# A graph layer on one core: raw segment sums go from PSUM into SBUF, and the aggregate weights are applied once at the end by matmuls on the strided sums

## What was changed

The copy of each window's sum into SBUF and the product with `w_agg` are taken out of the window loop: VectorE adds the raw 65x64 sum from PSUM straight into `sums`, which has 65 rows now. TensorE waits for the add of the window before, since the sum's PSUM bank is read by it. At the end ScalarE's copies and TensorE's transposes are replaced by float32 matmuls, whose stationary operand is the strided view of the sums (65 rows, 125 nodes 100 floats apart) and whose moving operand is `w_agg`. VectorE loads the number of windows and signals TensorE that all are added.

```diff
--- before.py
+++ after.py
@@ -122,9 +122,8 @@
         raw_rstd = sb("raw_rstd", [P, RAW * T])
         msg = sb("msg", [P, 3, T, H + 1])
         hot = sb("hot", [P, T, W])
-        seg = sb("seg", [H + 1, W])
         sums_all = sb("sums_all", [P, N + W])
-        sums = sums_all[0:H, :]
+        sums = sums_all[0:H + 1, :]
         t_all = sums_all[0:NP, 0:NJ * H]
 
         lo_p = sb("lo_p", [P, NCH])
@@ -139,7 +138,7 @@
         base_tab = sb("base_tab", [1, NCH], I32)
         first_tab = sb("first_tab", [1, NCH + 1], I32)
         big = sb("big", [P, UNITS * UNIT * NP])
-        agg_in = big[0:H, :].rearrange("k (u j p) -> k u j p", u=UNITS, j=UNIT)
+        agg_in = sums[:, 0:N].rearrange("k (p j) -> k j p", p=NP)
         raw_sq = big[:, 0:RAW * T * H // 2]
         zero_row = big[0:1, RAW * T * H // 2:RAW * T * H // 2 + NCH]
         raw_h = h_blk[:, 0, 0:T * H]
@@ -158,7 +157,6 @@
         ps_hi = bank(6, 2).rearrange("p (i n) -> p i n", n=P)
         ps_edge = [bank(0), bank(5), bank(6)]
         ps_seg = bank(1)
-        ps_fold = bank(7)
         ps_q = bank(2, 2)
         ps_rawT = bank(4)
         ps_wagg = bank(1)
@@ -191,8 +189,8 @@
 
         idx_ready, u_ready, z_ready, msg_ready = sem("idx_ready"), sem("u_ready"), sem("z_ready"), sem("msg_ready")
         sums_zero = sem("sums_zero")
-        hot_ready, rel_moved, seg_ready, seg_copied, folded, sums_added = (
-            sem("hot_ready"), sem("rel_moved"), sem("seg_ready"), sem("seg_copied"), sem("folded"), sem("sums_added"))
+        hot_ready, rel_moved, seg_ready, sums_added, sums_whole = (
+            sem("hot_ready"), sem("rel_moved"), sem("seg_ready"), sem("sums_added"), sem("sums_whole"))
 
         raw_summed, raw_averaged, raw_centred, raw_squared, raw_var_ready, raw_std_ready, raw_rstd_ready = (
             sem("raw_summed"), sem("raw_averaged"), sem("raw_centred"), sem("raw_squared"), sem("raw_var_ready"),
@@ -200,8 +198,8 @@
         raw_h_ready, raw_turned, raw_copied, raw_z_ready = (
             sem("raw_h_ready"), sem("raw_turned"), sem("raw_copied"), sem("raw_z_ready"))
 
-        agg_copied, upd_ready, y_ready, y_squared, var2_ready, std2_ready, rstd2_ready = (
-            sem("agg_copied"), sem("upd_ready"), sem("y_ready"), sem("y_squared"), sem("var2_ready"),
+        upd_ready, y_ready, y_squared, var2_ready, std2_ready, rstd2_ready = (
+            sem("upd_ready"), sem("y_ready"), sem("y_squared"), sem("var2_ready"),
             sem("std2_ready"), sem("rstd2_ready"))
         normed, shifted, gelu_ready, result_ready = sem("normed"), sem("shifted"), sem("gelu_ready"), sem("result_ready")
         last_shifted, last_result_ready = sem("last_shifted"), sem("last_result_ready")
@@ -473,17 +471,6 @@
                 messages(i, False)
 
 
-            windows = act.value_load(first_tab[0:1, NCH:NCH + 1], min_val=NCH, max_val=1 << 20)
-            act.wait_ge(sums_added, windows)
-            sums_v = sums[:, 0:N].rearrange("k (p j) -> k j p", p=NP)
-
-            def update_copies(i):
-                for u in range(UNITS):
-                    g = i * UNITS + u
-                    if i:
-                        act.wait_ge(upd_ready, g - UNITS + 1)
-                    nc.scalar.copy(agg_in[:, u, :, :], sums_v[:, g * UNIT:(g + 1) * UNIT, :]).then_inc(agg_copied, 1)
-
             def gelu(i):
                 if i < FB - 2:
                     act.wait_ge(shifted, i + 1)
@@ -494,14 +481,11 @@
 
 
 
-            update_copies(0)
             for i in range(FB):
                 act.wait_ge(y_ready, (i + 1) * UNITS)
                 if i:
                     act.wait_ge(var2_ready, i)
                 nc.scalar.activation(sq[:], hq[0:NP, final_cols(i)], ACT.Square).then_inc(y_squared, 1)
-                if i + 1 < FB:
-                    update_copies(i + 1)
                 act.wait_ge(var2_ready, i + 1)
                 js = slice(i * FJ, (i + 1) * FJ)
                 nc.scalar.activation(std[:, js], var[:, js], ACT.Sqrt, bias=eps[0:NP, 1:2],
@@ -610,13 +594,11 @@
                     with pe.Fori(first, end) as w:
                         pe.wait_ge(msg_ready, c + 1)
                         pe.wait_ge(hot_ready, w + 1)
+                        pe.wait_ge(sums_added, w + 1)
                         for t in range(T):
                             last = nc.tensor.matmul(ps_seg[0:H + 1, 0:W], msg[:, place(k), t, :], hot[:, t, :],
                                                     start=(t == 0), stop=(t == T - 1))
                         last.then_inc(seg_ready, 1)
-
-                        pe.wait_ge(seg_copied, w + 1)
-                        nc.tensor.matmul(ps_fold[0:H, 0:W], w_agg[:], seg[:], start=True, stop=True).then_inc(folded, 1)
                     if with_q and k == 1:
                         pe.wait_ge(hT_back, 16 * i + (16 - 16 * RAW))
                         for q in range(PAIRS):
@@ -638,14 +620,14 @@
             def updates(i, first):
                 for u in range(UNITS):
                     g = i * UNITS + u
-                    pe.wait_ge(agg_copied, g + 1)
                     if not first:
                         pe.wait_ge(y_ready, g - UNITS + 1)
                     for j in range(UNIT):
-                        last = nc.tensor.transpose(ps_upd[u][0:NP, j * H:(j + 1) * H], agg_in[:, u, j, :],
-                                                   ident[0:H, 0:H])
+                        last = nc.tensor.matmul(ps_upd[u][0:NP, j * H:(j + 1) * H], agg_in[:, g * UNIT + j, :],
+                                                w_agg[:], start=True, stop=True)
                     last.then_inc(upd_ready, 1)
 
+            pe.wait_ge(sums_whole, 1)
             for i in range(FB):
                 updates(i, not i)
 
@@ -786,9 +768,7 @@
                     skip_runtime_bounds_check_because="the last window starts at or below the highest dst")
                 window = sums[:, bass.ds(start, W)]
                 dve.wait_ge(seg_ready, w + 1)
-                nc.vector.tensor_copy(seg[:], ps_seg[0:H + 1, 0:W]).then_inc(seg_copied, 1)
-                dve.wait_ge(folded, w + 1)
-                nc.vector.tensor_tensor(window, window, ps_fold[0:H, 0:W], ALU.add).then_inc(sums_added, 1)
+                nc.vector.tensor_tensor(window, window, ps_seg[0:H + 1, 0:W], ALU.add).then_inc(sums_added, 1)
 
             def load_base(c):
                 return dve.value_load(base_tab[0:1, bass.ds(c, 1)], min_val=0, max_val=N - 1)
@@ -834,6 +814,7 @@
                         nc.vector.tensor_tensor(by_node(hq[0:NP, cols]), by_node(ps_q[0:NP, 0:BJ * H]),
                                                 over_j(b3_c[:], BJ), ALU.add).then_inc(q_ready, 1)
 
+            dve.sem_inc(sums_added, 1)
             argument(0, 0, 0)
             with dve.Fori(0, RAW) as i:
                 edge_round(i, mixed=True)
@@ -844,6 +825,9 @@
             edge_round(ROUNDS - 1, final=True)
 
 
+            windows = dve.value_load(first_tab[0:1, NCH:NCH + 1], min_val=NCH, max_val=1 << 20)
+            dve.wait_ge(sums_added, windows + 1)
+            dve.sem_inc(sums_whole, 1)
             dve.wait_ge(q_ready, NB)
 
             def add_updates(i):
```

## The program it belongs to

```python
h = jnp.maximum(_layernorm(x, axis=-1), 0.0)
msg = jnp.concatenate([h[src], edge_attr_16], axis=-1)
msg = jax.nn.gelu(msg @ W1 + b1)
msg = msg @ W2 + b2
agg = jax.ops.segment_sum(msg, dst, num_segments=12500)
u = jnp.concatenate([h, agg], axis=-1) @ W3 + b3
u = _layernorm(u, eps=1e-6) * ln_scale + ln_bias
out = x + jax.nn.gelu(u) + h
```

## The kernel as it stood

| | before |
|---|---|
| time, median of 3 | 3993.13 us |
| span of the profiled execution | 3990.4 us (its own time is not listed apart; the three timed runs took 3992.07, 3993.13 and 3999.39 us) |
| busy PE / PEld / DVE / ACT / POOL | 1968.9 / 1348.9 / 1041.9 / 517.8 / 2989.1 us |
| chain that ended last | POOL 71%, issue 26%, everything else 3% |
| granted TensorE clock, 1000 to 3900 us and 3930 to 3991 us | 0.50 of full speed in both |
| last gather issued / last window added / end | 3918.1 / 3925.2 / 3990.4 us |
| VectorE busy from 3930 to the end | 45.10 of 61 us |

### Its profile

One profiled execution on the slowest core, in us unless ns is written; L12 is line 12 of the kernel. 1 busy time (PEld: TensorE's weight loads), 2 busy tenths in 40 slices (PEclk: granted clock), 3 DMA queues, 4 the chain that ended last, 5 costly groups with the idle time before them and its releaser, 6 DMA issues.

```text
span 3990.4 us, 48305 instructions
## 1 busy us (share of the span) xinstructions
PE 1968.9 (49%) x9206; PEld 1348.9 (34%) x9207; DVE 1041.9 (26%) x3251; ACT 517.8 (13%) x1362; POOL 2989.1 (75%) x3150
## 2 busy tenths in 40 slices
PE   3666555444444444444444444444444444444444
PEld 2444333333333333333333333333333333333333
DVE  6222222222222222222222222222222222222225
ACT  4111111111111111111111111111111111111114
POOL 7777777777777777777777777777777777777774
PEclk7555555555555555555555555555555555555555
DMA  5111111111111111111111111111111111111111
GB/s 128 35 34 34 43 43 42 34 33 33 33 33 33 33 33 33 33 33 33 33 32 33 33 33 33 33 33 33 33 33 33 33 33 33 33 33 33 33 33 40
DMA packets 166166, 144.62 MB, mean 36 GB/s; under 512 B 61988, under 2 KB 112116, under 8 KB 165896
## 3 DMA queue, kind: packets, MB, share of 16 engines
q0 software_dynamic: 100000, 102.60, 14.5%
q1 hardware_dynamic: 66152, 41.86, 3.7%
HBM read 134.62 MB, written 6.40 MB: 35 GB/s over the span
## 4 chain that ended last, share of the span: by engine, by line
POOL 71%; issue 26%; POOLq 1%; PE 1%; DVE 1%; ACT 0%; DMA 0%; DVEq 0%; ACTq 0%
POOL rows L357 70%; POOL raw L344 1%; PE psum L645 1%; POOLq L354 0%; POOLq L351 0%; ACT big L485 0%; POOLq L355 0%; DVE hq L863 0%; DVE hq L868 0%; ACT sq L502 0%; DMA rows<-table,idx 0%; PE psum L614 0%; DVE hq L861 0%; PE psum L619 0%; DVE hq L853 0%
## 5 line engine op out<-in xcount | busy, mean ns | idle before, releaser
L357 POOL DMA_INDIRECT rows<-table,idx x3075 | 2908.1, 946 | 937.3 <-issue 937.0
L619 PE MATMUL psum<-seg,w_agg 65*64 65x64 f32 x1250 | 296.7, 341 | 1646.3 <-DVE seg L789 1646.3
L614 PEld LDWEIGHTS psum<-hot,msg 128*65 128x65 f32 x6250 | 769.6, 227 | 653.2 <-DVE hot L775 647.0
L614 PE MATMUL psum<-hot,msg 128*65 128x64 f32 x6250 | 821.6, 317 | 242.3 <-DVE hot L775 241.4
L574 PE MATMUL psum<-w_edge,edge 81*128 81x320 f32 x1230 | 876.5, 816 | 52.2 <-issue 52.2
L619 PEld LDWEIGHTS psum<-seg,w_agg 65*64 65x64 f32 x1250 | 180.0, 205 | 1761.8 <-DVE seg L789 1761.8
L454 ACT ACTIVATE msg<-rows 128x320 f32<-128x320 f32 x615 | 289.3, 470 | 3281.2 <-DVE rows L771 3281.2
L771 DVE TENSOR_TENSOR rows<-rows,psum 128x320 f32<-128x320 f32 x615 | 299.9, 488 | 1554.1 <-DMA rows<-table,idx 1547.7
L775 DVE TENSOR_TENSOR hot<-dst_all,iota 128x320 f32<-128x320 f32 x625 | 307.4, 492 | 386.4 <-issue 343.5
L574 PEld LDWEIGHTS psum<-w_edge,edge 81*128 81x128 f32 x1230 | 308.3, 312 | 131.1 <-issue 74.9
L781 DVE TENSOR_SCALAR dst_all<-dst_all (+1 forms) x625 | 114.2, 183 | 511.4 <-issue 511.3
(11 more groups left out here) (99 smaller groups left out, 343.8 us busy)
## 6 DMA issues: line engine op xcount, KB each, us to landing
rows<-table,idx POOLq DMA_INDIRECT x3075, 2.4
edge<-in_edge_t SPq DMA_DIRECT2D x625, 40.0 KB, 1.7
hT<-hq SPq DMA_DIRECT2D x10, 312.5 KB, 2.5
xr<-in_x SPq DMA_DIRECT2D x5, 600.0 KB
table<-sums_all SPq DMA_DIRECT2D x10, 300.0 KB
out<-xr SPq DMA_DIRECT2D x5, 600.0 KB
dst_all<-in_dst_t SPq DMA_DIRECT2D x1, 1562.5 KB, 13.9
src_all<-in_src_t SPq DMA_DIRECT2D x1, 1412.5 KB, 13.1
```

The lines of the kernel that those rows point to most:

```text
L357: nc.gpsimd.indirect_dma_start(out=rows[:, k, t * H:(t + 1) * H], out_offset=None, in_=table, in_offset=bass.IndirectOffsetOnAxis(ap=idx[: ...
L614: last = nc.tensor.matmul(ps_seg[0:H + 1, 0:W], msg[:, place(k), t, :], hot[:, t, :], start=(t == 0), stop=(t == T - 1))
L619: nc.tensor.matmul(ps_fold[0:H, 0:W], w_agg[:], seg[:], start=True, stop=True).then_inc(folded, 1)
```

## Forecast, written ahead of the run

The prediction took GpSimd's gathers to bound the loop; at the end, the last addition coming 6 to 7 us later, less 1 to 2 us back, gave about +5 us: 3998 us, 8 in 10 between 3984 and 4014 us.

## Timing with the edit

About level: a run takes 0.17% more time than it did.

The kernel after the change takes 3999.65 us (median of 20 runs, 3998.23 to 4001.26), the kernel before 3992.43 us beside it (median of 20). The ratio is 1.0017, 95% interval 1.001 to 1.0024: slower by 7.2 us. That is 0.18%, within the 0.2% that the forecast counted as no change, though the interval doesn't hold a ratio of 1 and reaches past 0.2%.

The account below looks back on a forecast made before the run.

Parts of the forecast that it names:

- The window loop gives nothing back: Window loop: 3075 GpSimd gathers, 3845 us together, bound it; work leaving VectorE and TensorE saves nothing in 624 of 625 windows.
- the last two windows: After the last gather: without copy and product the addition starts 0.89 us earlier in each, 1.8 us.
- TensorE's new wait: Window loop: the wait is met before the one-hot matrix that TensorE also needs, so it costs nothing.
- TensorE's earlier start: At the end: TensorE starts about 2.4 us earlier, through shorter last windows and no first ScalarE copy to wait for.
- The load of the number of windows: Before TensorE's end work: VectorE's load, some 0.4 us, replaces ScalarE's first copy, which held TensorE 1.1 us.
- The stream of matmuls: At the end: 200 instructions at 0.225 us, paced by loads of 125 columns, take 45 us, 9 us more.
- bad case: At the end: a strided load at half speed makes matmuls 80 us or more, time about 4033 us; slower by over 0.2%: 0.32.
- ScalarE's freedom: At the end: rid of 25 us of copies, ScalarE does gelus earlier, GpSimd's residuals collide less with VectorE; 1 to 2 us back.
- The strongest way to the other side: At the end: clock rises from 0.50 or load costs little; ends near 3984 us; faster by over 0.2%: 0.12.
- The pace with TensorE out of the way: At the end, if TensorE isn't waited for: VectorE's own work, some 6.9 us a group against 7.85, sets the pace, near 3984 us.
- The sum: Whole kernel: earlier start, longer TensorE stream and 1 to 2 us back add to about +5 us, 3998 us.

## Review

### Why the prediction was right

**The main cause.** The kernel became 7.2 us slower (3999.65 against 3992.43 us) because the end of it hangs on TensorE, and TensorE got 200 instructions there in place of 100. A float32 matmul is two instructions in the trace, a float32 transpose one, and each of them, before and after, loads 125 columns. In the kernel after, the 200 take 46.1 us without a pause, 0.2306 us each. Before, from the first transpose to the last addition of an update, it was 36.45 us, because TensorE, ScalarE's copies and VectorE's additions waited for one another there. So this stretch grew by 9.70 us; TensorE started 1.98 us earlier, the work behind the stretch was 0.26 us shorter and the last gathered rows came 0.36 us earlier, which leaves the 7.1 us between the two profiles.

Two runs show that the stream of instructions is the cause. With the count halved (transposes straight from the strided sums, one for each column of nodes, the window loop as before) the kernel took 3984.31 us. With the load cut to 65 columns and nothing else in TensorE's work changed, an instruction took 0.1224 us and the kernel 3983.55 us. Both are over 15 us under the kernel after, and in both TensorE waits for VectorE. Of the two factors only the count is what the change altered.

**The window loop gives nothing back: right.** The forecast said that 3075 gathers at 1.25 us hide all the work taken out of the loop, except in the last two windows (it writes 624 of 625 once, but its sum counts two). In the kernel after, GpSimd's idle time between gathers is 937.0 us, 936.7 of it issue, against 937.3 before, while VectorE is 108 us less busy. With the loop's part alone in place, the work between the last gathered rows and ScalarE's first copy was 1.6 us shorter; 1.8 was forecast. The time, 3991.49 us, doesn't tell this apart from nothing. TensorE's new wait for the addition of the window before ended ahead of its wait for the one-hot matrix, as forecast: the profile puts all 2189.4 us of idle time ahead of the loop's matmuls down to the one-hot matrix, and VectorE runs that addition just before it builds the matrix (3920.71 and 3920.94 in the last windows).

**TensorE's earlier start: mechanism right, a little too large.** 2.4 us were forecast, 1.98 measured. Of them 1.6 us are the last two windows, where 1.8 had been put. The load of the number of windows, with its wait and its signal, took 0.8 us from the end of the last addition (3923.20) to the first instruction (3924.00), where 0.4 had been put.

**The stream of matmuls: right in size, by an incomplete reason.** The forecast said that the columns of the load set the pace and put an instruction at 0.225 us, 9 us more for the stretch; 0.2306 and 9.70 us were measured. It gave no working for the 0.225; beside it stood 0.25 us for a load of 125 columns with 128 moving columns, and 0.13 us for one of 65 with 64. The runs bear the load out: 65 columns took 0.1224 us with the same moving operand, and half the moving columns with the same load brought an instruction only from 0.25 (25.0 us for 100 in the kernel before) to 0.23 us. What the forecast left out of its sum is the stride. With neighbouring sums as the operand an instruction took 0.2113 us and the kernel 3997.96 us: 3.9 us of the 46 are the stride. The Trainium skill, in "SBUF — State Buffer", section "Door 1: The DMA port swizzle", says that reads within one 16-byte line go at full bandwidth and that each access that crosses to a new line pays a penalty. The trace agrees in kind, and gives 0.019 us on 125 columns, 9%, not the half speed that the forecast named as its bad case. The Trainium skill, in "TensorE: Matmul & The Clock Gate", section "LDWEIGHTS (loading the stationary operand)", gives a load in ns as its columns divided by 1.2, 104 ns for 125 as an estimate from it. The trace doesn't agree: neighbouring float32 columns take 211 ns here at a granted clock of 0.50, twice that. By the Trainium skill's figure the stream would have come out at under half its length, and the change as a gain.

**ScalarE's freedom would give 1 to 2 us back at the end: wrong.** From the last addition of an update to the end it is 27.35 us, against 27.61. The forecast had two halves here. The first came true: ScalarE was less busy (492.4 us against 517.8), and the first gelus of the end began 2.45 us ahead of that last addition (3967.70 and 3970.15), where before they began 0.34 us behind it. The second failed: GpSimd's residuals, which wait for those gelus, didn't collide less with VectorE for starting earlier. In the kernel after:

```profile
3967.70 2.43 ACT L479 ACTIVATE hq<-hq 125x1280 f32<-125x1280 f32 x2
...
3969.05 6.99 POOL L372 TENSOR_TENSOR xr<-hq,xr 125x1280 f32<-125x1280 f32 x2 [1.42 <-ACT hq L479]
...
3970.80 2.51 DVE L845 TENSOR_TENSOR hq<-hq,rstd 125x1280 f32<-125x1280 f32 x1
...
3973.34 4.05 DVE L847 TENSOR_TENSOR hq<-hq,scale_row 125x1280 f32<-125x1280 f32 x1
```

In the kernel before, the same stretch:

```profile
3963.13 2.43 ACT L492 ACTIVATE hq<-hq 125x1280 f32<-125x1280 f32 x2
...
3964.48 7.29 POOL L374 TENSOR_TENSOR xr<-hq,xr 125x1280 f32<-125x1280 f32 x2 [2.91 <-ACT hq L492]
3964.96 4.07 DVE L863 TENSOR_TENSOR hq<-hq,scale_row 125x1280 f32<-125x1280 f32 x1
...
3970.35 2.77 DVE L868 TENSOR_TENSOR hq<-hq,bias_row 125x1280 f32<-125x1280 f32 x1
```

VectorE's multiplications take 1.49 us where GpSimd is quiet. Beside the residuals two of them took 2.51 and 4.05 us in the kernel after, 3.6 us more than alone. In the kernel before one multiplication took 4.07 us and the addition of the bias 2.77 us (alone it takes 1.48, as at 3978.70 in the kernel after), 3.9 us more than alone. The collision moved to another instruction and nearly kept its size; the 0.3 us between the two is what the end gained. The last residuals do the same in both kernels: two instructions of VectorE take 4.09 and 4.05 us after and 4.05 and 4.05 us before, 5 us more than alone. No run took GpSimd's residuals away, so what the end would be without them is open.

**The strongest way to the other side: didn't happen.** The forecast gave a chance that dense work would lift the granted clock from 0.50, so that TensorE is no longer waited for. Stretches of the kernel after: 2 us early in the loop, and the whole stream at the end (us, busy time of PE, PEld, DVE, ACT, POOL with instructions, granted clock, DMA share, GB/s):

```profile
410.00:412.00 2.00, 0.05 (x1) 0.00 (x0) 0.88 (x4) 0.67 (x2) 1.70 (x2) 1.00 0.24 53
3923.00:3971.00 48.00, 46.12 (x200) 45.93 (x200) 25.40 (x41) 11.72 (x13) 10.68 (x4) 0.50 0.00 0
```

In the stream TensorE is busy for 46.12 us on end, and the clock stays at 0.50, its 1.2 GHz level. In the kernel before:

```profile
0.00:60.00 60.00, 22.36 (x162) 21.27 (x163) 49.05 (x59) 31.23 (x44) 47.16 (x58) 0.95 0.74 189
...
3926.00:3963.00 37.00, 25.28 (x100) 22.77 (x100) 25.03 (x38) 32.44 (x35) 8.73 (x3) 0.50 0.00 1
```

It was 0.95 over the first 60 us, with TensorE busy for 22 of them, and 0.50 at the end. In the kernel after the clock did rise to 1.00, its 2.4 GHz level, for short stretches of the loop, as between 410 and 412 us. TensorE had worked without a pause from 406.19 on before it rose, and stood idle before it fell:

```profile
406.19 1.36 PE L599 MATMUL psum<-hot,msg 128*65 128x64 f32 x10 [1.75 <-DVE hot L757]
407.35 2.17 PE L605 MATMUL psum<-w_pair,hT 128*125 128x128 f32 x10
409.35 0.70 PE L558 MATMUL psum<-w_edge,edge 81*128 81x320 f32 x2
...
413.62 1.38 PE L558 MATMUL psum<-w_edge,edge 81*128 81x320 f32 x2
```

The Trainium skill, "TensorE: Matmul & The Clock Gate", section "What's actually happening", says that activity releases the throttle. The trace agrees with it early in the loop; at the end, with 46 us of work, it does not, and why stays open, since no run was made for it. The rows at the two levels give the price: the two instructions of L558 took 0.70 us at the upper level and 1.38 us at the lower. As an estimate from that ratio, the stream at the upper level would have taken some 23 us, half of 46.1, and the kernel would have come near the 3983.55 us of the run with the narrow load.

**The pace with TensorE out of the way.** For the case that VectorE sets the pace the forecast put 6.9 us a group and an end near 3984 us. The two kernels with a short TensorE stream (65 columns, or strided transposes) showed 6.29 us a group, and 3983.55 and 3984.31 us. Part of the difference is that five additions that follow each other without waiting take 1.73 us together, not five times the 0.42 us of one.

**The sum.** The forecast added up to +5 us. The start gave 0.4 us less than it said, the stream took 0.7 us more and the end gave 0.7 to 1.7 us less: all three misses lie on one side and none hides another, so the sum is no luck. The mechanism, loop hidden and TensorE's stream paid in full, is the one that the runs show.

### What to carry to other kernels

Work hidden under a loop that another engine sets is free; moved behind the loop, it is paid in full. Here 625 copies and products went out of a place where they cost 1.6 us, and a hundred float32 matmuls with loads of 125 columns came in where each costs 0.46 us. Before a transpose is replaced by a float32 matmul, count instructions (a float32 matmul is two, a transpose one) and the columns that each loads. The useful half of this change was to drop ScalarE's copies, and with the cheap product left in the loop that alone gave 8.2 us (3984.31 against 3992.55).

### What the runs showed of the hardware

- At a granted clock of 0.50 a float32 load of 125 columns set a pace of 0.2113 us an instruction where the columns lie together and 0.2306 us at a step of 100 floats; 65 strided columns took 0.1224 us.
- One instruction of a strided float32 matmul (65x125 by 65x64) and a strided float32 transpose (64x125) have the same pace, 0.231 and 0.234 us. The matmul costs double, 0.46 us, because it is two instructions.
- 46 us of TensorE work without a pause (125 float32 columns loaded, 64 moving) left the granted clock at 0.50, while early in the loop it stood at 1.00 from 410 to 412 us, behind ten instructions with 125 columns loaded and 128 moving.
- A multiplication or addition of VectorE on two 125x1280 float32 operands took 1.48 or 1.49 us alone and up to 4.09 us beside GpSimd's residuals.
- The 3,075 gathers don't feel 108 us less of VectorE's work beside them: 946 ns each in both kernels.
